# A mixture of experts by tiles of routed tokens, with the router beside the next batch's attention

### What is the reference?

```python
def _L0_xattn_ref(q, k, v, Wq, bq, Wo, bo):
    ...
    qp = (q @ Wq.T + bq).reshape(b, l, H, E)
    kp = (k @ Wq.T + bq).reshape(b, s, H, E)
    vp = (v @ Wq.T + bq).reshape(b, s, H, E)
    scores = jnp.einsum('blhe,bshe->bhls', qp, kp)
    attn = jax.nn.softmax(scale * scores, axis=-1)
    out = jnp.einsum('bhls,bshd->blhd', attn, vp)
    ...
    return out @ Wo.T + bo

def _L0_ffn_ref(x, wg1, bg1, wg2, bg2, We, be):
    E, K = (20, 2)
    xf = x.reshape(-1, Dv)
    h = jax.nn.gelu(xf @ wg1 + bg1, approximate=False)
    logits = (h @ wg2 + bg2)[:, :E]
    probs = jax.nn.softmax(logits, axis=-1)
    top_vals, top_idx = jax.lax.top_k(probs, K)
    gates = jnp.zeros((N, E), xf.dtype).at[jnp.arange(N)[:, None], top_idx].set(top_vals)
    def body(y, eb):
        We_e, be_e, g_e = eb
        return (y + g_e[:, None] * (xf @ We_e + be_e), None)
    y, _ = jax.lax.scan(body, y0, (We, be, gates.T))
    return y.reshape(Bv, Sv, -1)

x = x + _L0_xattn_ref(_layernorm(x), ctx_1024, ctx_1024, ...)
x = x + _L0_ffn_ref(_layernorm(x), ...)
```

### What does the change do?

The router of a batch (output projection, normalisation, hidden layer, logits, the two best experts) now runs in the units of the next batch's attention; the last batch's runs between the expert tiles. A matmul with a triangular matrix counts each token's rank within its expert, and GpSimd scatters the normalised tokens with an indirect DMA into a region of DRAM for each expert. Tables made on the core say for each tile of 128 rows which expert it belongs to and at which row it starts; the engines load both into registers. The number of tiles is fixed at what the worst split would need: 43 for the first three batches, 27 for the last. A tile's rows are loaded, transposed, multiplied with the expert's weights in plain F32, given the bias, and stored; then GpSimd gathers two rows for each token and VectorE adds them with their gates. Zeros are written into the regions, and all 20 experts' weights are loaded, ahead of the second group's maxima on the same DMA queue. The high and low parts are gone from the projection, the hidden layer and the experts, and the loops over batches are unrolled.

```diff
+    PHASES = ((0, 1, 2), (3,))
+    TOKENS = [len(chunks) * L for chunks in PHASES]
+    TILES = [(TOP_K * n + NX * (P - 1)) // P for n in TOKENS]
+    START = (0, TILES[0])
+    ALL = sum(TILES)
+    FULL = max(TOKENS) // P
...
+    ROWS_IN, ROWS_T, ROWS_OUT, FETCHED = 4, 3, 4, 8
...
+    T_ATT, T_PROJ, T_NORM, T_HIDE, T_SCORE, T_EXP, T_RANK = 3, 5, 13, 16, 19, 20, 26
+    T_COMBINE = START[1] + 4
...
+            def scatter(c):
+                pool.wait_ge(row_ready, c + 1)
+                pool.wait_ge(norm_ready, LT * (c + 1))
+                for t in range(LT):
+                    for i in range(TOP_K):
+                        nc.gpsimd.indirect_dma_start(
+                            xs[PHASE[c]], bass.IndirectOffsetOnAxis(ap=row_at[:, c, i, t:t + 1], axis=0),
+                            x2_norm[:, c % 2, t, :], None).then_inc(scattered[c], 16)
+
+            def fetch(ph, n0):
+                for i in range(ROWS_OUT):
+                    pool.wait_ge(made_stored[i], 16 * len(range(i, START[ph] + TILES[ph], ROWS_OUT)))
+                pool.wait_ge(back_ready, ph + 1)
+                n = n0
+                for c in PHASES[ph]:
+                    for t in range(LT):
+                        for i in range(TOP_K):
+                            wait(pool, combined, n - FETCHED + 1)
+                            nc.gpsimd.indirect_dma_start(
+                                fetched[:, n % FETCHED, :], None, ys[ph],
+                                bass.IndirectOffsetOnAxis(ap=back_at[:, c, i, t:t + 1], axis=0)).then_inc(
+                                    got[n % FETCHED], 16)
+                            n += 1
...
+            sp.wait_ge(consts_ready, CONSTS)
+            for ph in range(2):
+                sp.dma_start(xs[ph][0:PAST[ph]].rearrange("(e r) d -> r e d", e=NX)[0:P],
+                             zeros[:].unsqueeze(1).to_broadcast([P, NX, D])).then_inc(zeroed, 16)
+                sp.dma_start(xs[ph][PAST[ph]:PAST[ph] + P], zeros[:]).then_inc(zeroed, 16)
+            for e in range(NX):
+                sp.dma_start(we_t[:, e], we[e].rearrange("(k p) o -> p k o", p=P)).then_inc(we_loaded, 16)
...
+            def load_rows(n):
+                ph = 0 if n < START[1] else 1
+                wait(sp, rows_turned, n - ROWS_IN + 1)
+                if n == 0:
+                    sp.wait_ge(keyed_done, 5 * UNITS * NG * B)
+                    sp.wait_ge(zeroed, 64)
+                if n == START[ph]:
+                    sp.wait_ge(row_tab_ready, ph + 1)
+                    for c in PHASES[ph]:
+                        sp.wait_ge(scattered[c], 16 * PAIRS_IN)
+                row = sp.value_load(row_tab[0:1, ph, n - START[ph]:n - START[ph] + 1], min_val=0,
+                                    max_val=PAST[ph])
+                sp.dma_start(rows_in[:, n % ROWS_IN, :], xs[ph][bass.ds(row, P), :]).then_inc(rows_loaded[n % ROWS_IN], 16)
+
+            def store_rows(n):
+                ph = 0 if n < START[1] else 1
+                sp.wait_ge(made_copied, n + 1)
+                at = (n - START[ph]) * P
+                sp.dma_start(ys[ph][at:at + P, :], rows_out[:, n % ROWS_OUT, :]).then_inc(made_stored[n % ROWS_OUT], 16)
...
+            for n in range(ROWS_IN):
+                load_rows(n)
+            for n in range(ALL):
+                store_rows(n)
+                if n + ROWS_IN < ALL:
+                    load_rows(n + ROWS_IN)
+            for c in range(B):
+                store_out(c)
...
+                nc.vector.tensor_tensor(
+                    chosen[:, c].rearrange("p i t x -> p (i t) x"),
+                    iota_x[:].unsqueeze(1).to_broadcast([P, PAIRS_IN, NX]),
+                    top_at_f[:].rearrange("p i t -> p (i t)").unsqueeze(2).to_broadcast([P, PAIRS_IN, NX]),
+                    ALU.is_equal).then_inc(chosen_ready, 1)
+                dve.wait_ge(chosen_ready, c + 1)
+                wait(dve, rank_done, c)
+                nc.vector.tensor_tensor(either[:], chosen[:, c, 0], chosen[:, c, 1], ALU.add).then_inc(either_ready, 1)
...
+                ranks = psum[:, bank, 2 * P:2 * P + LT * NX].rearrange("p (t x) -> p t x", t=LT)
+                nc.vector.tensor_tensor(ranked[:], ranks, held[:, ph].unsqueeze(1).to_broadcast([P, LT, NX]),
+                                        ALU.add).then_inc(rank_read, 1)
+                dve.wait_ge(rank_read, c + 1)
+                nc.vector.tensor_tensor(held[:, ph], held[:, ph], psum[:, bank, 3 * P:3 * P + NX], ALU.add).then_inc(held_added, 1)
+                nc.vector.tensor_tensor(placed[:, c], chosen[:, c],
+                                        ranked[:].unsqueeze(1).to_broadcast([P, TOP_K, LT, NX]),
+                                        ALU.mult).then_inc(placed_ready, 1)
+                dve.wait_ge(placed_ready, c + 1)
+                nc.vector.tensor_reduce(row_f[:, c], placed[:, c], AX_X, ALU.add).then_inc(row_f_ready, 1)
+                dve.wait_ge(row_f_ready, c + 1)
+                nc.vector.tensor_copy(row_at[:, c], row_f[:, c]).then_inc(row_ready, 1)
...
+            def add_expert(n):
+                ph = 0 if n < START[1] else 1
+                if n == 0:
+                    dve.wait_ge(be_loaded, 16)
+                dve.wait_ge(made, n + 1)
+                wait(dve, made_stored[n % ROWS_OUT], 16 * (n // ROWS_OUT))
+                e = dve.value_load(expert_tab[0:1, ph, n - START[ph]:n - START[ph] + 1], min_val=0, max_val=NX - 1)
+                nc.vector.tensor_tensor(rows_out[:, n % ROWS_OUT, :].unsqueeze(1), psum[:, MADE[n % 2], 0:D].unsqueeze(1),
+                                        be_rows[:, bass.ds(e, 1), :], ALU.add).then_inc(made_copied, 1)
+
+            def combine(n):
+                c, t, i = n // PAIRS_IN, n // TOP_K % LT, n % TOP_K
+                dve.wait_ge(got[n % FETCHED], 16 * (n // FETCHED + 1))
+                if i:
+                    dve.wait_ge(combined, n)
+                nc.vector.scalar_tensor_tensor(out=total[:, LT * c + t, :], in0=fetched[:, n % FETCHED, :],
+                                               scalar=top[:, c, t, i:i + 1], in1=total[:, LT * c + t, :],
+                                               op0=ALU.mult, op1=ALU.add).then_inc(combined, 1)
...
-                            nc.vector.scalar_tensor_tensor(
-                                out=total[:, LT * c + u, :], in0=psum[:, EXPERT + u, e * D:(e + 1) * D],
-                                scalar=gates[:, c % 2, u, bass.ds(2 * p + e, 1)], in1=total[:, LT * c + u, :],
-                                op0=ALU.mult, op1=ALU.add).then_inc(expert_in, 1)
...
-                    wait(pe, expert_in, PER * (PAIRS * c + p - 1) + 4 * (t // 2 + 1))
-                    for m, (a, w, k) in enumerate(TERMS):
-                        last = nc.tensor.matmul(psum[:, EXPERT + t, :], x2_t[c % 2][:, a, k, t * P:(t + 1) * P],
-                                                w_t[:, bass.ds(p, 1), w, k, :], start=(m == 0),
-                                                stop=(m == len(TERMS) - 1))
-                    last.then_inc(expert_done, 1)
...
+            def turn_rows(n):
+                pe.wait_ge(rows_loaded[n % ROWS_IN], 16 * (n // ROWS_IN + 1))
+                wait(pe, rows_copied, n - 1)
+                for k in range(KC):
+                    last = nc.tensor.transpose(psum[:, TURNED[n % 2], k * P:(k + 1) * P],
+                                               rows_in[:, n % ROWS_IN, k * P:(k + 1) * P], ident[:])
+                last.then_inc(rows_turned, 1)
+
+            def expert(n):
+                ph = 0 if n < START[1] else 1
+                if n == START[ph]:
+                    pe.wait_ge(expert_ready, ph + 1)
+                e = pe.value_load(expert_tab[0:1, ph, n - START[ph]:n - START[ph] + 1], min_val=0, max_val=NX - 1)
+                pe.wait_ge(rows_copied, n + 1)
+                wait(pe, made_copied, n - 1)
+                for k in range(KC):
+                    last = nc.tensor.matmul(psum[:, MADE[n % 2], 0:D], rows_t[:, n % ROWS_T, k * P:(k + 1) * P],
+                                            we_t[:, bass.ds(e, 1), k, :], start=(k == 0), stop=(k == KC - 1))
+                last.then_inc(made, 1)
 
...
+                        if c >= 0:
+                            for h in range(2):
+                                if (g, uu) == TURN_ATT[h][0]:
+                                    turn_att(c, h, TURN_ATT[h][1])
+                                if (g, uu) == PROJECT[h][0]:
+                                    project_out(c, h, PROJECT[h][1])
+                                if (g, uu) == where(c, TURN_NORM, LAST_TURN_NORM)[h][0]:
+                                    turn_norm(c, h, where(c, TURN_NORM, LAST_TURN_NORM)[h][1])
+                            if (g, uu) == where(c, HIDE, LAST_HIDE)[0]:
+                                hide(c, where(c, HIDE, LAST_HIDE)[1])
+                            if (g, uu) == where(c, SCORE, LAST_SCORE)[0]:
```

(191 more changed lines are left out.)

830 lines of the change are left out of this document (371 added, 459 removed).

### Where does the old version spend its time?

One profiled execution on the slowest core, in us unless ns is written; L12 is line 12 of the kernel. 1 busy time (PEld: TensorE's weight loads), 2 busy tenths in 40 slices (PEclk: granted clock), 3 DMA queues, 4 the chain that ended last, 5 costly groups with the idle time before them and its releaser, 6 DMA issues.

```text
span 736.5 us, 11371 instructions
## 1 busy us (share of the span) xinstructions
PE 672.0 (91%) x3649; PEld 392.0 (53%) x3649; DVE 562.6 (76%) x1007; ACT 341.4 (46%) x463; POOL 45.8 (6%) x38
## 2 busy tenths in 40 slices
PE   6878467999999999999999998879999999999997
PEld 5767222333333333333333334268888888888885
DVE  4887695889888989988989883178687677768665
ACT  4554004677777777777877886730400200110000
POOL 2000000000000000000000121123501000000000
PEclk9999655999999999999999999989999999999999
DMA  5998995145553345543345020223100000000000
GB/s 174 323 360 256 302 191 146 30 60 89 87 83 56 58 70 88 87 72 62 55 75 87 8 79 17 65 82 125 58 0 30 0 0 29 1 0 28 1 0 28
DMA packets 51780, 61.99 MB, mean 84 GB/s; under 512 B 14434, under 2 KB 37406, under 8 KB 51742
## 3 DMA queue, kind: packets, MB, share of 16 engines
q1 hardware_dynamic: 45406, 55.21, 32.8%
q10 hardware_dynamic: 6336, 6.29, 2.6%
HBM read 39.86 MB, written 21.23 MB: 83 GB/s over the span
## 4 chain that ended last, share of the span: by engine, by line
PE 63%; ACT 10%; DVE 10%; issue 4%; DMA 1%; SPq 0%; DVEq 0%; ACTq 0%
PE psum L1271 29%; PE psum L1174 11%; PE psum L1184 10%; ACT probs L830 9%; DVE max_part L917 8%; PE psum L1149 5%; PE psum L1211 2%; PE psum L1163 2%; DMA q_stack<-max_rows 1%; PE psum L1229 1%; PE psum L1155 1%; PE psum L1198 1%; ACT o_raw L818 1%; DVE total L1060 1%; PE psum L1221 0%
## 5 line engine op out<-in xcount | busy, mean ns | idle before, releaser
L917 DVE TENSOR_REDUCE max_part<-psum 128x2 f32<-128x1024 f32 x256 | 295.4, 1219 | 49.6 <-PE psum L1149 49.0
L830 ACT ACTIVATE probs<-psum 128x1024 f32<-128x1024 f32 (+1 forms) x320 | 259.1, 851 | 99.8 <-PE psum L1174 92.6
L1060 DVE SCALAR_TENSOR_TENSOR total<-psum,gates,total 128x256 f32<-128x256 f32 x320 | 137.4, 479 | 62.7 <-PE psum L1271 58.3
L1174 PE MATMUL psum<-q_stack,w_t 50*128 50x512 f32 x512 | 148.9, 481 | 17.9 <-ACT probs L830 7.3
L1174 PEld LDWEIGHTS psum<-q_stack,w_t 50*128 50x128 f32 x512 | 60.9, 188 | 155.2 <-ACT probs L830 128.6
L1149 PE MATMUL psum<-w_t,q_stack 48*128 48x512 f32 x512 | 124.5, 463 | 14.3 <-DVE max_part L917 8.5
L1184 PE MATMUL psum<-probs,w_t 128*17 128x512 f32 x1024 | 137.3, 608 | 0.0
L1271 PE MATMUL psum<-w_t,x_t 128*128 (+1 forms) x480 | 113.4, 395 | 0.0
L1271 PE MATMUL psum<-w_t,q_stack 128*128 (+1 forms) x480 | 110.5, 390 | 0.0
L1271 PEld LDWEIGHTS psum<-w_t,x_t 128*128 128x128 f32 x480 | 90.3, 190 | 19.0 <-issue 0.2
L1271 PEld LDWEIGHTS psum<-w_t,q_stack 128*128 128x128 f32 x480 | 89.7, 188 | 18.7 <-DVE total L1060 0.2
(11 more groups left out here) (109 smaller groups left out, 356.3 us busy)
## 6 DMA issues: line engine op xcount, KB each, us to landing
w_t<-k_parts SPq DMA_DIRECT2D x96, 128.0 KB, 4.7
k_parts<-stage SPq DMA_DIRECT2D x16, 512.0 KB, 7.8
q_stack<-q_parts SPq DMA_DIRECT2D x96, 64.0 KB, 3.9
w_raw<-in_L_ffn_We_dram SPq DMA_DIRECT2D x20, 256.0 KB, 4.8
v_parts<-v_stage SPq DMA_DIRECT2D x8, 544.0 KB, 8.9
w_t<-v_parts SPq DMA_DIRECT2D x16, 272.0 KB, 5.7
c_in<-in_ctx_dram ACTq DMA_DIRECT2D x8, 512.0 KB, 7.0
q_parts<-stage SPq DMA_DIRECT2D x8, 512.0 KB, 9.3
```

What stands on the lines that cost most here:

```text
L830: nc.scalar.activation(probs[:, uu % 2, at:at + count, :], psum[:, bank:bank + count, :], ACT.Exp, scale=SCALE).then_inc(exp_done, 1)
L917: nc.vector.tensor_reduce(max_part[:, group % 2, 2 * h:2 * h + 2, t, half:half + 1], psum[:, bank:bank + 2, :], AX_X, ALU.max).then_inc(sc ...
L1060: nc.vector.scalar_tensor_tensor(out=total[:, LT * c + u, :], in0=psum[:, EXPERT + u, e * D:(e + 1) * D], scalar=gates[:, c % 2, u, bass.d ...
L1174: last = nc.tensor.matmul(psum[:, KEYED + n - at if count == 2 else SINGLE, :], k_stack[held, g, h, st * P:(st + 1) * P], q_stack[held, g, ...
```

### What were the times without the change?

| | |
|---|---|
| time, median of 3 runs | 738.73 us (736.53 to 740.11) |
| profiled execution: its own time, and its span | 738.33 us, 736.5 us |
| busy: TensorE, its weight loads, VectorE | 672.0, 392.0, 562.6 us |
| busy: ScalarE, GpSimd | 341.4, 45.8 us |
| expert matmuls (L1271) | first at about 478 us, last ends near 732 us |
| share of the chain that ended last: TensorE at L1271 | 29% |
| four transposes of 128x128 in F32 (L1163) | 0.75 us |

### Did it help?

The kernel now needs 2.0% more time.

The changed kernel takes 754.1 us (median of 4 runs, 747.23 to 757.22), against 738.88 us before: 1.0197 times as long, with a 95% interval of 1.0113 to 1.0281. The profiled execution took 747.23 us with a span of 745.5 us; before it was 738.33 and 736.5. It is the quickest of the four, so the trace shows 9 us of the slowdown, and the other 6 us between the medians lie in executions that no trace follows.

The account below looks back on a forecast made before the run. Bounds: a chain over TensorE, exponentials and maxima in the attention, then TensorE alone in the experts. Attention 478 + router 35 + transfers 15 + start 4 + tiles 154 + last router 8 + end 18 = 712, with margin 716 us; range 660 to 785.

Parts of the forecast that it names:

- the router beside the attention: Attention: router work of three batches on TensorE, VectorE and ScalarE lengthens a chain with little slack, 35 us in all.
- The block of zeros and weights ahead of the second group's maxima: Attention's start: about 10 MB of zeros and weights queue ahead of the second group's maxima, 15 us.
- The pace of the tiles: Expert stage: load of tile n + 4 waits for addition of tile n; 2.2 us a tile, 154 us for 70.
- Start and end of the expert stage: Expert stage: 4 us to start, 18 us for the last stores, gathers and output.
- The other side: Expert tiles: register loads and dynamic transfers make each cost 3 us, about 770 us in all; chance of slower 0.38.

### Why was the prediction wrong?

The prediction had the kernel at 716 us and faster; it is slower by about 2%, at 754.1 us. The main cause of the outcome: the expert stage gave back 64 us of its 258, and the attention, which now carries the router of three batches and a block of transfers, grew by 73, from an end at 478.9 us to one at 551.9. Against the prediction's sum of 712 us the traced span of 745.5 us is 33.5 too long. 24 of these are the router beside the attention and 7 the start of the expert stage; the other terms came out within 2 us each.

- **The step that failed is the price of the router beside the attention.** The prediction put "about 11 us of router work on TensorE, 11 on VectorE and 7 on ScalarE" for each of three batches, figures given without a row, at 35 us in all; they cost 59 (from the first to the last group's result, 394.7 us against 335.5). On TensorE the router's matmuls took about 15 us a batch, 5 of them the rank, an estimate from the busy times of their lines. The mechanism, a chain with little slack, was right as far as the rank shows it; the term was mis-sized. Of the 24 us missing, 18 are the rank: with the rank's matmuls in bfloat16 and nothing else changed, the same stretch took 376.6 us, which leaves 41 for the router.
- **Why the rank was dear.** It is only 14 matmuls with 20 columns each, but in F32 each of them is two records with a weight load of their own: 28 records, 6.1 us in a row on the chain in the third batch's first group. Half of that is the clock, which had fallen to its lower level (0.50, so 1.2 GHz) behind a wait of TensorE for VectorE, and stayed there until 349.5 us; the same 28 records took 3.2 us where the clock was at 1.00, between the expert tiles. The other two ranks in the attention took 4.7 and 5.1 us. The matmuls of the attention behind the first were slowed as well (1.84 us instead of 0.98). In bfloat16 a rank took 0.5 to 0.6 us, and the group 24.9 us instead of 32.4. At the full level one weight load of the rank took 192 ns in F32 and 95 to 98 ns in bfloat16. The page TensorE: Matmul & The Clock Gate of the Trainium skill, section Weight-path perf modes, says that fast weight load is on for 128 weights that are not FP32. The traces agree with that, by the two figures above.
- **The last group** of the attention holds routing, rank, the first half of the last batch's projection and no maxima of a next group: 38.5 us instead of 21.7, at a clock of 0.60. With the rank in bfloat16 it took 29.9 us at 0.71, with 22 spare matmuls 34.1 at 0.80, though with the spare matmuls the kernel's span stayed the same (745.4 us). This points to the clock as part of the cost; how much of it, no run shows.
- **The block of zeros and weights ahead of the second group's maxima** was put at 15 us and cost 13.8: the first group's result came at 157.2 us instead of 143.4, and at 144.5 us with the transfers spread over seven groups. The step was right, its size in part by luck. It was taken from a wait of 9.46 us that the prediction gave to the second group's maxima, but that was the landing of the first group's; for the second group's TensorE had no wait at all before, and had 12.2 us after.
- **The pace of the tiles** was put at 2.2 us, set not by TensorE but by the load of tile n + 4, which waits for the addition of tile n. That was right, and it is where the rest of the expected gain went: 70 tiles took 163.4 us with the last batch's router, against 162 forecast (154 and 8), while their matmuls kept TensorE busy for 88.8 us. With the load issued ahead of the store they took 133.4 us and the kernel 721.79. That the size came out so well is luck in part. The forecast had one transfer at 4.7 us and a guess for the register loads; they measured 2.1 us and 0.42 to 0.49 us. On the other side, one round of the loop, 6.35 and 7.58 us in two of them, moved it on by three tiles only, because the transposes of tile n + 4 hold up the matmuls of tile n + 3. The page DMA: Bandwidth & Descriptors, section Anatomy of one DMA, of the Trainium skill gives about 2.0 us plus the bytes at 436 GB/s for a transfer issued by GpSimd, so an estimate of 2.3 us for 128 KB. The tile loads, issued on another queue, are close to it with 2.1 us; the loads of key parts in the same trace, also 128 KB each, are not, with 4.8.
- **Start and end of the expert stage** were put at 4 and 18 us. From the last group's result to the first expert matmul it was 10.6 us (551.9 to 562.5): the row loads stand behind four moves of the attention's output of 0.6 us each on the DMA queue's engine, and behind another 2.9 us of register loads and issues there. The last store, gathers and output took 19.6 us (725.9 to 745.5).
- **The other side** named by the prediction, tiles of 3 us, is not what happened: the kernel became slower with tiles of 2.3 us.

With the transfers spread, the rank in bfloat16 and the loads ahead of the stores, the kernel takes 683.01 us, 0.9221 times the kernel before. So the change is worth it here; three details of how it was put in gave away more than it won. No run separates what the tiles of routed tokens gain from what the plain F32 product, in place of the three products of high and low parts, does to it. What is left of the router beside the attention still costs 41 us, and no run takes these apart.

### What carries over to other kernels?

Work that is moved beside a stage with little slack can cost its full length on the chain, as the rank did here, and more where TensorE's clock is at its lower level meanwhile. Count it by records and weight loads, not by columns, and give matmul operands that are only 0 and 1 a narrow type, as the rank's were in bfloat16. When one loop loads, computes and stores on one DMA queue, issue the next load ahead of the store; otherwise the load waits for the end of a tile that it has nothing to do with. Transfers that nobody needs for hundreds of us should not stand ahead of the 4 KB ones that the next group waits for.

### What did the runs show of the hardware that was not expected?

- The same wait of TensorE (idle of 1.33 and 0.39 us while VectorE chose the experts) was followed by a clock of 0.50 for about 10 us in one kernel, and by 1.00 throughout in the one with the rank in bfloat16. In the first the clock fell by 339.50 us, ahead of the rank's first record at 340.09. What decides it these runs do not tell.
- An F32 matmul with 20 columns took about 0.43 us at the lower clock and 0.23 at the full one (14 in 6.1 and in 3.2 us), as two records with a weight load each. Weight loads were under way all the time: they were busy all 3.00 us of 342 to 345 us.
- An indirect DMA of 128 rows kept GpSimd busy for about 1 us (996 ns in the scatter, 951 in the gather), and the two gathers at the end that lie on the chain landed 4.2 and 2.7 us after their issue.
